# A two-layer graph network: transposes as plain products, the zeroing moved, and new layer ends

### Which function is being tuned?

```python
# twice (layer 0, then layer 1 with other weights and other edge features):
h = jnp.maximum(_layernorm(x, axis=-1), 0.0)
x = x + layer(h, node_vec1, src, dst, edge_attr_4, edge_features)
# layer, in short (layer 0):
s0, s1 = linear(h) * z                      # skip
h0, h1 = linear(h) * z                      # table of node rows
w = silu(edge_features @ W_fc1 / np.sqrt(NEF)) @ W_fc2 / np.sqrt(RN)   # layer 1: edge_query @ tp_weight
m = products(w, h[edge_src], edge_attr)     # scalar and vector parts
agg = jax.ops.segment_sum(m, edge_dst, num_segments=N)
out = c_s * skip + c_x * linear(agg) * z
```

### What does the change do?

- The two transposes of a tile in the node phase become plain products with the identity.
- GpSimd zeroes only the first 10 tiles of `acc[0]` in the node phase. ScalarE's queue zeroes the other 41 in the first four passes of layer 0, 11 or 10 tiles a pass, and SyncE waits for each piece before it stores the windows of that pass. A further term in the check of the windows' bounds covers this.
- In a pass, `output(i - 1)` stands ahead of `aggregate(i, 1)` on TensorE, and `window_sums(i - 1)` ahead of `pack` on ScalarE.
- `accin` gets a third buffer, so that the loads of the last three tiles need not wait for each other.
- In layer 0's end the node steps of the tiles t-3 and t-2 are placed earlier on TensorE, ScalarE and VectorE, and the Newton steps of t-1 and t are ordered anew.

```diff
--- before.py
+++ after.py
@@ -50,6 +50,12 @@
 NTILE = -(-N // TR)
 LAG = 3
 HEAD = LAG + 2
+ZERO_FIRST = 2 * BATCH
+ZERO_PIECES = [11, 10, 10, 10]
+ZERO_STEP = 1100
+assert ZERO_FIRST + sum(ZERO_PIECES) == ROWS // P and len(ZERO_PIECES) < HEAD
+assert all((ZERO_FIRST + sum(ZERO_PIECES[:g + 1])) * P >= ZERO_FIRST * P + ZERO_STEP * g for g in range(len(ZERO_PIECES)))
+assert ZERO_FIRST * P + ZERO_STEP * len(ZERO_PIECES) < ROWS
 NEWTON_SCALE = (1.0, 2.0, 16.0, 8192.0)
 RSQRT_BITS = float(0x5F3759DF - (1 << 31))
 assert LAST == 1 and TR * (NTILE - 1) < N <= TR * NTILE
@@ -318,9 +324,11 @@
                 by_sup_f = Pr[0:FG, :, :, :].rearrange("p b c w -> p (b c w)")[:, 0:QUAD * SUP].rearrange("p (q e) -> p q e", q=QUAD)
                 b_i = tmp("b_i", [FG, 3, QUAD], I32)
                 b_f = tmp("b_f", [FG, 3, QUAD])
-                ext = tmp("ext", [FG, 7, QUAD])
+                ext = tmp("ext", [FG, 8, QUAD])
                 due_i = tmp("due_i", [FG, 1], I32)
                 due_f = tmp("due_f", [FG, 1])
+                zeroed_i = tmp("zeroed_i", [FG, 1], I32)
+                zeroed_f = tmp("zeroed_f", [FG, 1])
                 worst = tmp("worst", [FG, 1])
                 worst1 = tmp("worst1", [1, 1])
 
@@ -412,6 +420,7 @@
                     pool.dma_start(base_sb[:, :], base_row).then_inc(big_in, 16)
                     pool.dma_start(src_sb[:, :], src_t[:, 0:NCH]).then_inc(big_in, 16)
 
+                    pool.iota(zeroed_i[:, :], [[0, 1]], base=ZERO_FIRST * P - WIN, channel_multiplier=ZERO_STEP).then_inc(consts, 1)
                     pool.iota(row_i[:, :], [[1, 2 * TR]], base=TR * (NTILE - 2), channel_multiplier=0).then_inc(consts, 1)
 
                     pool.wait_ge(small_in, 64)
@@ -512,6 +521,8 @@
 
                     dve.tensor_copy(win[:, :], win_i[:, :])
                     dve.tensor_copy(g_dead[:, :], g_deadi[:, :])
+                    dve.wait_ge(consts, 9)
+                    dve.tensor_copy(zeroed_f[:, :], zeroed_i[:, :])
                     dve.tensor_copy(due_f[:, :], due_i[:, :]).then_inc(d_chain, 1)
                     dve.tensor_tensor(ext[:, 2, :], b_f[:, 0, :], ext[:, 0, :], ALU.subtract)
                     dve.scalar_tensor_tensor(out=ext[:, 3, :], in0=ext[:, 1, :], scalar=float(1 - WIN), in1=b_f[:, 0, :], op0=ALU.add, op1=ALU.subtract)
@@ -519,13 +530,14 @@
 
                     dve.tensor_tensor(ext[:, 5, :], ext[:, 1, :], b_f[:, 2, :], ALU.subtract)
                     dve.wait_ge(d_chain, 6)
+                    dve.tensor_scalar(ext[:, 7, :], b_f[:, 0, :], zeroed_f[:, 0:1], None, ALU.subtract)
                     dve.scalar_tensor_tensor(out=ext[:, 6, :], in0=b_f[:, 0, :], scalar=-1.0, in1=due_f[:, 0:1].broadcast_to([FG, QUAD]), op0=ALU.mult, op1=ALU.add).then_inc(d_chain, 1)
                     dve.wait_ge(d_chain, 7)
-                    dve.tensor_reduce(out=worst[:, :], in_=ext[:, 2:7, :], op=ALU.max, axis=AX.XY).then_inc(chk, 1)
+                    dve.tensor_reduce(out=worst[:, :], in_=ext[:, 2:8, :], op=ALU.max, axis=AX.XY).then_inc(chk, 1)
 
                 def rows_of_last_sums(dve):
 
-                    dve.wait_ge(consts, 8)
+                    dve.wait_ge(consts, 9)
                     dve.tensor_copy(row_f[:, :], row_i[:, :])
                     g0 = QUAD * (NQUAD - 2)
                     for j in range(QUAD):
@@ -642,13 +654,11 @@
 
                     beside["gpsimd"](pool)
                     pool.wait_ge(loaded[1], 32)
-                    with pool.Fori(0, NBATCH) as q:
+                    for q in range(ZERO_FIRST // BATCH):
                         pool.wait_ge(row_done, q * (BATCH - 1) + 1)
                         zero_sums(q)
-                    for h in range(2):
-                        pool.dma_start(acc[n][h, NPAD:ROWS, :], zero[:, :]).then_inc(sums_zero, 16)
                     beside["gpsimd_end"](pool)
-                    pool.wait_ge(sums_zero, 32 * (NBATCH + 1))
+                    pool.wait_ge(sums_zero, 32 * (ZERO_FIRST // BATCH))
 
                 @block.vector
                 def _(dve):
@@ -726,8 +736,8 @@
                     def transposes(t, s):
                         pe.wait_ge(norm_done, t + 1)
                         wait_for(pe, hT_done, t - 1)
-                        nc.tensor.transpose(aps[s][0:3 * V1, P:2 * P], hn[:, s, S0:F], ident[:, :])
-                        nc.tensor.transpose(aps[s][0:3 * V1, 0:P], hn[:, s, 0:3 * V1], ident[:, :]).then_inc(t_ps, 1)
+                        nc.tensor.matmul(aps[s][0:3 * V1, P:2 * P], hn[:, s, S0:F], ident[:, :], start=True, stop=True)
+                        nc.tensor.matmul(aps[s][0:3 * V1, 0:P], hn[:, s, 0:3 * V1], ident[:, :], start=True, stop=True).then_inc(t_ps, 1)
 
                     def project(t, s, r):
                         pe.wait_ge(hT_done, t + 1)
@@ -861,12 +871,20 @@
             def selected_ps(t):
 
                 return hps[0:TR, 0:F] if t == NTILE - 2 else wps[1][0:TR, 0, 0:F]
+
+            def acc_slot(t):
+
+                return {NTILE - 1: 1, NTILE - 2: 2}.get(t, 0) if isinstance(t, int) else 0
 
             def wait_sums_loaded(eng, e, t):
                 if slot(t):
                     eng.wait_ge(e.acc_last, 16)
                 else:
                     eng.wait_ge(e.acc_in, 16 * (t + 1))
+
+            def zero_tiles(eng, h, first, last):
+                eng.dma_start(acc[0][h, first * P:last * P, :].rearrange("(t p) f -> p t f", p=P),
+                              zero[:, :].unsqueeze(1).broadcast_to([P, last - first, F])).then_inc(acc0_zero, 16)
 
             def radial_matmul(out_ap, lhs_slot, e0, w):
 
@@ -950,7 +968,7 @@
                 X1 = tmp("X1", [TR, NTILE * F])
                 g_S = tmp("g_S", [P, 4, P])
                 g_agg = tmp("g_agg", [P, 4, F])
-                accin = tmp("accin", [TR, 2, 2, F])
+                accin = tmp("accin", [TR, 3, 2, F])
                 k_h = tmp("k_h", [3 * V1, 2, TR])
                 n_st = [tmp(f"n_st{b}", [TR, 6]) for b in range(2)]
                 n_mv = [tmp(f"n_mv{b}", [TR, 2]) for b in range(2)]
@@ -1006,7 +1024,7 @@
 
                             def load_sums(t):
 
-                                b = slot(t)
+                                b = acc_slot(t)
                                 wait_for(sp, e.added, 0 if b else t)
                                 src = acc[n][:, tile_rows(t), :].rearrange("h p f -> p h f")
                                 sp.dma_start(accin[:, b, :, :], src).then_inc(e.acc_last if b else e.acc_in, 16)
@@ -1043,6 +1061,8 @@
                                 load_edges(i + 1, 0)
                                 if n == 0 and more_edges:
                                     load_edges(i + 1, 1)
+                                if n == 0 and isinstance(i, int) and 0 < i <= len(ZERO_PIECES):
+                                    sp.wait_ge(acc0_zero, 32 * i)
                                 if within(i - 1, 0, NQUAD):
                                     starts = [first_row(i - 1, j) for j in range(QUAD)]
                                     for j in range(QUAD):
@@ -1062,9 +1082,8 @@
                             def drain(then):
                                 last = NTILE - 1
                                 windows_stored(last - 2)
-                                load_sums(last - 2)
-                                load_sums(last)
-                                load_sums(last - 1)
+                                for t in range(last - 2, last + 1):
+                                    load_sums(t)
                                 then()
                                 for t in range(last - 3, last + 1):
                                     store_tile(t)
@@ -1097,6 +1116,9 @@
                         layers = [layer(L0), layer(L1)]
 
                         def zero_rest():
+                            for h in range(2):
+                                zero_tiles(sp, h, ZERO_FIRST, ROWS // P)
+                            sp.wait_ge(acc0_zero, 32)
                             for h in range(2):
                                 rest = (ROWS - TAIL0) // 3
                                 sp.dma_start(acc[1][h, TAIL0:ROWS, :].rearrange("(p k) f -> p k f", k=3),
@@ -1255,9 +1277,9 @@
                                     radial_weights(i + (j + 1) // QUAD, (j + 1) % QUAD)
                                     if n == 0 and j in (1, 2) and within(i - LAG - 1, 0, NTILE):
                                         (node_transposes, node_project)[j - 1](i - LAG - 1, g - 1)
-                                    aggregate(i, j)
                                     if j == 1 and within(i - 1, 0, NQUAD):
                                         output(i - 1)
+                                    aggregate(i, j)
                                     if within(g - 1, 0, NSUP):
                                         transposes(g - 1, (j - 1) % 2, i if j == 1 else None)
 
@@ -1280,18 +1302,21 @@
                                 if n == 0:
```

(53 more changed lines are left out.)

### What did one profiled run look like?

How to read it: one execution, slowest core, us unless ns; L and a number is a source line. 1 busy time by engine, 2 the same in 40 slices (tenths; PEclk the granted TensorE clock), 3 DMA queues, 4 the chain that set the end, 5 groups by cost and what they waited for, 6 DMA issues and landing times.

```text
span 2208.0 us, 76970 instructions
## 1 busy us (share of the span) xinstructions
PE 2027.4 (92%) x20442; PEld 1470.8 (67%) x20442; DVE 1546.0 (70%) x5121; ACT 1269.8 (58%) x6604; POOL 1611.7 (73%) x1720
## 2 busy tenths in 40 slices
PE   6889999999999999999989999999999999999998
PEld 6766667666666666666656666666666666666665
DVE  4567777777777777777766667766776776776775
ACT  6555555555555555555545566555655655555555
POOL 4577777777777777777747777777777777777775
PEclk9999999999999999999989999999999999999999
DMA  9544444444444444444433444443443443443443
GB/s 264 162 118 131 123 130 132 125 129 131 125 129 130 122 133 131 123 132 131 125 88 94 109 107 110 112 109 105 113 109 106 111 110 105 112 111 104 110 112 86
DMA packets 246669, 267.65 MB, mean 121 GB/s; under 512 B 73536, under 2 KB 208825, under 8 KB 246495
## 3 DMA queue, kind: packets, MB, share of 16 engines
q0 software_dynamic: 82976, 147.77, 26.0%
q1 hardware_dynamic: 142872, 107.26, 17.2%
q10 hardware_dynamic: 20775, 12.08, 1.9%
HBM read 219.44 MB, written 47.43 MB: 121 GB/s over the span
## 4 chain that ended last, share of the span: by engine, by line
PE 86%; issue 7%; DMA 1%; POOL 1%; DVE 1%; ACT 0%; SPq 0%; DVEq 0%; POOLq 0%
PE aps L900 30%; PE wps L880 16%; PE wps L878 12%; PE tps L927 8%; PE tps L1215 6%; PE hps L873 4%; PE tps L928 2%; PE tps L1217 2%; PE aps L1248 2%; PE tps L1219 1%; PE aps L1247 1%; POOL G L1135 1%; DMA G<-table,idx 1%; PE wps L940 1%; PE wps L939 0%
## 5 line engine op out<-in xcount | busy, mean ns | idle before, releaser
L1135 POOL DMA_INDIRECT G<-table,idx x1662 | 1574.6, 947 | 541.4 <-issue 457.7
L900 PE MATMUL aps<-Pr,S 128*32 128x160 f32 (+1 forms) x13296 | 706.5, 335 | 59.3 <-issue 45.6
L900 PEld LDWEIGHTS aps<-Pr,S 128*32 128x32 f32 x13296 | 444.0, 110 | 246.2 <-issue 186.3
L887 DVE TENSOR_TENSOR Pr<-wps,G 128x288 f32<-128x288 f32 x1385 | 549.7, 446 | 0.0
L1557 DVE TENSOR_TENSOR wps<-wps,meta_sb 128x96 f32<-128x96 f32 x552 | 145.2, 263 | 400.6 <-PE wps L878 203.1
L880 PE MATMUL wps<-tp_sb,query 64*128 64x224 f32 x1662 | 391.1, 369 | 0.0
L1378 ACT ACTIVATE agg_sb<-aps 128x64 f32<-128x64 f32 x554 | 122.1, 220 | 410.7 <-PE aps L900 381.7
L1563 DVE TENSOR_TENSOR S<-wps,meta_sb 128x384 f32<-128x384 f32 x552 | 307.0, 556 | 61.4 <-DVE wps L1557 46.6
L889 DVE TENSOR_TENSOR Pr<-wps,G 128x384 f32<-128x384 f32 x554 | 303.3, 547 | 60.4 <-DMA G<-table,idx 54.1
L880 PEld LDWEIGHTS wps<-tp_sb,query 64*128 64x128 f32 x1662 | 291.6, 188 | 62.5 <-issue 59.5
L905 ACT ACTIVATE agg_sb<-aps 32x32 f32<-32x32 f32 x1662 | 312.9, 188 | 19.4
(11 more groups left out here) (170 smaller groups left out, 1828.2 us busy)
## 6 DMA issues: line engine op xcount, KB each, us to landing
query<-query_t SPq DMA_DIRECT2D x139, 192.0 KB
G<-table,idx POOLq DMA_INDIRECT x1662
rad<-split_d SPq DMA_DIRECT2D x417, 54.0 KB
accin<-acc SPq DMA_DIRECT2D x138, 113.8 KB
acc<-sums SPq DMA_DIRECT2D x544, 20.0 KB
acc<-zero POOLq DMA_DIRECT2D x20, 400.0 KB, 8.2
acc<-zero ACTq DMA_DIRECT2D x69, 113.8 KB
split_d<-rad_p SPq DMA_DIRECT2D x70, 108.0 KB
```

Of the source, the lines that this page charges most:

```text
L887: return dve.tensor_tensor(out_p[:, :, col:col + 3 * V1].rearrange("p c (d v) -> p c d v", d=3), w[:, :, w_col:w_col + V1].unsqueeze(2).br ...
L900: return nc.tensor.matmul(out_ap, s_ap, p_ap[:, cols], start=start, stop=stop, tile_position=tile)
L1135: pool.indirect_dma_start(out=G[:, j, c, :], out_offset=None, in_=table[n][:, :], in_offset=bass.IndirectOffsetOnAxis(ap=idx[:, j, c:c + 1 ...
```

### How long did it take before?

| | |
|---|---|
| Time, median of 3 runs | 2209.54 us (2206.35 to 2210.0) |
| The profiled execution: time, span | 2209.9 us, 2208.0 us |
| Busy share of the span: PE, PEld, DVE, ACT, POOL | 92%, 67%, 70%, 58%, 73% |
| DMA `G<-table,idx`, issued by GpSimd (L1135) | 1662 issues, 1574.6 us busy, 947 ns each |
| DMA `acc<-zero`, GpSimd's queue | 20 of 400 KB, 8.2 us to landing |
| DMA `acc<-zero`, ScalarE's queue (this is `acc[1]`) | 69 of 113.8 KB |
| Last gather of layer 0 ends / first of layer 1 begins | 1126.97 us / 1152.28 us |

### What did the forecast say?

The prediction took GpSimd's gathers to bound the kernel where the change reaches most often, so each layer's gather start and tail count. Its terms, -9 +1 -1.5 -2 -0.5, summed to -12 us: 2197.5 us, range 2189 to 2204 us.

### Did it help?

Run time stayed within half a per cent, down by 0.28%.

| | before | changed |
|---|---|---|
| Median of 11 runs each | 2211.33 us (2206.35 to 2218.2) | 2205.22 us (2199.0 to 2212.71) |
| Ratio, with 95% interval | | 0.9972 (0.996 to 0.9983) |
| The profiled execution: time, span | 2209.9, 2208.0 us | 2200.91, 2199.1 us |
| Busy share PE, PEld, DVE, ACT, POOL | 92, 67, 70, 58, 73% | 94, 68, 71, 58, 73% |
| Mean granted clock over the span | 0.989 | 0.956 |

The change takes about 6 us off. The profiled execution of the changed kernel is one of its fastest, so the two traces differ by 8.9 us and the medians by 6.1 us; the 3 us between are in no trace.

What follows compares the result with a forecast made beforehand.

Steps and rivals of the forecast that it cites:

- The middle of a layer is paced by GpSimd: From 200 to 600 us GpSimd issues one gather per 1.25 us; putting the output product first saves nothing there.
- the zeroing's term: Node phase, 40 to 60 us: zeroing transfers cost 42 to 46 instructions at 0.20 us; moving them saves about 9 us.
- the term for the plain products: Node phase, TensorE: plain products may save or cost about a microsecond; nothing for them in the sum.
- the dip from 40 to 60 us: Node phase: TensorE runs only 54 instructions there, against 96 and 100 in 20 to 40 and 60 to 80 us.
- The moved zeroing: First passes of layer 0: 6.6 MB at about 110 GB/s on top of 129 stays under 300; 1 us for delayed gathers.
- The forecast's own way to the other side: Node phase's own transfers make the dip; moved zeroing holds up four passes 1.5 us each: about 2214 us; slower, chance 0.04.
- The output product ahead of the aggregation: TensorE, each pass: saves nothing mid-layer, can only shorten TensorE's lag behind the last gather.
- Boundary between the layers: GpSimd stands still 25.31 us until the last table rows are stored; earlier node steps and a smaller TensorE lag shorten this.
- -1.5 for the node steps: Layer boundary: pulling two tiles' node steps forward should take away about 1.5 us.
- -2 for TensorE's lag: Layer boundary: a smaller lag of TensorE behind the last gather should save about 2 us more.
- Layer 1's end: End of layer 1: a saving of 0.5 us expected.

### Why the prediction had the direction right and the size wrong

**Main cause.** GpSimd issues 1,662 gathers at 1.25 us each, so the time moves by when they start and by what they lose. The gathers of layer 0 start 13.9 us earlier, mainly because the zeroing no longer fills the DMA engines in the node phase: with the zeroing alone put back they started at 84.10 us instead of 70.98 us, and the kernel took 2216.06 us instead of 2205.22 us. Against that stand 4.5 us more of waits up to gather 84, which the moved zeroing makes, and a boundary between the layers that gave nothing. The trace's sum is -8.9 us, and the medians differ by 6.1 us. The forecast was 12 us faster. The node phase gave 4.9 us more than forecast, and the moved zeroing, the boundary and layer 1's end 3.5, 3.5 and 0.9 us less. So the sum came nearer than its terms, by luck, and the 2.8 us between trace and medians are not explained.

**The middle of a layer is paced by GpSimd: right.** The forecast held that the order inside a pass buys nothing there. From 200 to 600 us GpSimd issues 320 gathers before and after, although TensorE's granted clock fell from 1.00 to 0.94 and its busy time rose from 368 to 385 us.

**Node phase, forecast -9 us, measured -13.9 us: the zeroing's term was right, the term for the plain products was missing.** With the zeroing moved and the two transposes put back, the first gather started at 74.98 us, 9.9 us earlier than before: that is the dip from 40 to 60 us, and the zeroing made it. The plain products bring the other 4.0 us, where the forecast put nothing in the sum and said only that they may save or cost about a microsecond. It took 0.20 us an instruction for TensorE's fixed price, and that was the price at the lower clock level: the same product took 0.69 us with transposes in the stream and 0.41 us with plain products. The Trainium skill, page "TensorE: Matmul & The Clock Gate", section "Part 4: PE-mode transpose", says that the full clock does not engage for transposes, since they do not count as TensorE activity the way products do. The trace agrees, and here the products between the transposes stayed slow too. The plain products are worth 0.2 us while the zeroing is in the node phase: alone they left the first gather at 84.67 us, since ScalarE then waits 11.4 us for a store of table rows. Two limits lay over one another: moving the zeroing is worth 9.9 us without the plain products and 13.7 us with them (84.67 against 70.98 us).

**The moved zeroing, forecast +1 us, measured +4.5 us: the first step that failed.** The argument was one of bandwidth: 110 GB/s on top of 129 stays under the 300 that the core had reached. The forecast's own way to the other side, 6 us of held-up gathers, was nearer. The bandwidth was there (209 GB/s from 120 to 140 us), but what a pass waits for is how long small stores take to land. A window store of 20 KB stands on the chain of waits for 5.3 us, and loads and stores that must follow them came on the path: 24% of the chain from 125 to 160 us is window stores, where with the zeroing back in the node phase no transfer is on the chain at all. SyncE waited 14.4 us for window stores over 67 us of the first passes, and 5.1 us over the same stretch with the zeroing back; the added wait for the zeroing itself was 1.0 us. Issuing the store of the radial features' split parts ahead of the window stores did not help: the waits were still 3.94 us, the first gather started 1.6 us later, and the time was 2204.31 us. The load of the sums took its place on the chain. The Trainium skill, page "DMA: Bandwidth & Descriptors", section "Issuing engines are not separate DMA queues", says that transfers issued by different engines run on the same 16 DMA engines and interleave; the waits agree, as stores of SyncE's queue came late while ScalarE's queue carried the zeroing. How the engines share their time between them was not isolated.

**The output product ahead of the aggregation (and on ScalarE the window sums ahead of the packing), forecast to matter only at a layer's end: the second step that failed.** First, it pays for itself in the early passes, beside the moved zeroing: with the old order put back on both engines the kernel took 2214.74 us, and GpSimd lost 13.7 us up to gather 84 instead of 5.55 us. The window stores started later in the pass there, and SyncE waited 10.5 us for the window sums instead of 1.8 us. So the gain from moving the zeroing hangs on this second part. With the new order the move took the kernel from 2216.06 to 2205.22 us. With the old order there was no gain: 2214.08 us for the kernel before with plain products alone, and 2214.74 us with the zeroing moved too (these two also differ in the layer ends). That last kernel is slower than the kernel before (ratio 1.0025, 95% interval 1.0008 to 1.0041). Second, the new order lowers TensorE's clock in layer 0. The four kernels with the new order were granted 0.91 to 0.94 from 200 to 1080 us, the four with the old one 0.99 to 1.00. The cleanest pair is the changed kernel against the one with nothing but the order put back: 0.94 and 0.93 against 0.99 and 1.00, with the same 77,090 instructions. What the low clock costs is open. The changed kernel lost 2.7 us between gathers 84 and 830, the kernel before 2.65 us; with the zeroing back and the new order it was 9.8 us, but 16.6 us were also lost at 0.99, with the old order and the store of the split parts issued ahead. Why the order lowers the clock stays open too.

**Boundary between the layers, forecast -3.5 us (-1.5 for the node steps, -2 for TensorE's lag), measured 0.0 us: the third step that failed, in its second half.** The first half was right in this trace: from the last aggregation to the first gather of layer 1 it is 16.40 us instead of 17.85 us (16.3 to 18.0 us in the other kernels with the new ends). The second went the other way: TensorE's lag behind the last gather rose from 7.47 to 8.91 us. TensorE ran at the lower level shortly before: the stretch from 1100 to 1110 us was granted 0.50. That the low clock there makes this lag is an inference. The lag was 4.2 to 6.1 us in the other three kernels with the new order, although their clock over layer 0 was as low, and 6.3 to 7.7 us in the other three with the old order; it also varies with how far GpSimd was held up before. The whole boundary was 22.1 to 25.5 us in the other kernels with the new ends.

**Layer 1's end, forecast -0.5 us: nothing.** From gather 831 to the end it is 1055.7 us before and 1056.1 us after. The chain of waits that ends both traces runs through the last window sums into the last selection, and no load of `accin`, which got the third buffer, is on it.

### What carries over to other kernels?

Find the engine that paces the long stretch, list the starts of its instructions in both traces, and account for a change as its first start, its losses and its gaps; here that split a 6 us result into a gain of 14 us and what was given back. Do not price moved transfers by bandwidth alone: look which small store or load has others issued or waiting behind it in that stretch, and what it costs when it lands late. Where two limits lie over one another, as the zeroing and the slow clock did, a part that is worth 0.2 us alone can be worth 4 us beside the other, so test it in both settings.

### What did the runs show of the hardware?

- Float32 transposes in TensorE's stream kept the products beside them at the lower clock level for the whole node phase: 0.69 us against 0.41 us for the same product, and 333 ns against 192 ns for its weight load. The clock column reads 1.00 for that stretch before the change, but it has no record behind it: the first clock record is at 98 us before and at 91 us with the transposes put back, and at 22 to 30 us in the six kernels with plain products. So there the durations are the evidence.
- The clock record lies some 10 us behind the durations. In the changed kernel it reads 0.50 from 1103.8 to 1124.3 us, while the weight loads of one product (L896) took 333 ns instead of 189 ns from 1093.3 to 1112.9 us.
- The order of instructions alone, the output product ahead of the aggregation on TensorE and the window sums ahead of the packing on ScalarE, took the granted clock of 880 us of layer 0 from 0.99 or more to 0.94 or less; the four kernels with either order agree. In layer 1 it stayed at 0.99 to 1.00 in either order.
- A small store can be slow at moderate load: in the changed kernel a window store of 20 KB is on the chain for 5.30 us at 138 us, while the core moved 209 GB/s from 120 to 140 us, well under the 303 GB/s of 20 to 40 us.
